# A row buffer of its own for the last but one batch, and copies in larger blocks at the end of the attention stage

## The diff under test

The last but one batch gets a row buffer `srow_late`, which lies over the arena's places of `qs`, `qT`, `ropet` and `kropet`; these places move behind `srow`, ahead of `DOWN_LAST`. Its rows are written once the last scores are computed (`s_mm`), without a wait for the batch before. GpSimd sends two of its choices in the last but one step's third group and the other six behind the schedule. In the last steps ScalarE makes the copies in blocks of two or four at other places. On VectorE `weigh` moves ahead of the residual add in the third group, and `fill_rows` from the fourth group to the end of the third, in all steps; for the two own buffers it stands right behind `weigh`.

```diff
--- before.py
+++ after.py
@@ -88,7 +88,13 @@
             return arena[:, NE * D - used[0]:NE * D - used[0] + n]
 
         srow = carve(TOPK * ROW)
+        region = carve(2 * GH * ROT + ROT + 4 * GH * P)
         DOWN_LAST = (NE * D - used[0]) // D
+        srow_late = region[:, 0:TOPK * ROW]
+        qs = region[:, 0:1024].rearrange("p (a h c) -> p a h c", a=2, h=GH)
+        qT = region[:, 1024:2048].rearrange("p (a h c) -> p a h c", a=2, h=GH)
+        ropet = region[:, 2048:2560].rearrange("p (a h c) -> p a h c", a=2, h=GH)
+        kropet = region[:, 2560:2624]
         wc = carve(NH // 2 * D).rearrange("p (n d) -> p n d", d=D)
         wdq = carve(DK * QC).rearrange("p (k c) -> p k c", k=DK)
         wk = carve(DK * P).rearrange("p (k c) -> p k c", k=DK)
@@ -99,10 +105,6 @@
         ktok = carve(P)
         kT = carve(P)
         kval = carve(LAT)
-        ropet = carve(2 * GH * ROT).rearrange("p (a h c) -> p a h c", a=2, h=GH)
-        kropet = carve(ROT)
-        qs = carve(2 * GH * P).rearrange("p (a h c) -> p a h c", a=2, h=GH)
-        qT = carve(2 * GH * P).rearrange("p (a h c) -> p a h c", a=2, h=GH)
         ex = carve(2 * GH * P).rearrange("p (a h c) -> p a h c", a=2, h=GH)
         eT = carve(2 * GH * P).rearrange("p (a h c) -> p a h c", a=2, h=GH)
         zT = carve(2 * GH * LAT).rearrange("p (a k c) -> p a k c", a=2, k=2)
@@ -175,7 +177,7 @@
         place = short(NE)
         placem = short(NE)
         slot8 = sb("slot8", [P, TOPK])
-        slots = sb("slots", [P, 2, TOPK], I32)
+        slots = sb("slots", [P, 3, TOPK], I32)
 
         cnt = sb("cnt", [NE, 16])
         ntile = sb("ntile", [NE, 1])
@@ -187,7 +189,7 @@
         tabi = sb("tabi", [1, 2, NT + QUAD], I32)
 
         xt = sb("xt", [P, XB, ROW])
-        outrow = [srow.rearrange("p (k r) -> p k r", k=TOPK), xt[:, :, :]]
+        outrow = [srow.rearrange("p (k r) -> p k r", k=TOPK), xt[:, :, :], srow_late.rearrange("p (k r) -> p k r", k=TOPK)]
         tabf = picked[:, :, :].rearrange("p k e -> p (k e)").rearrange("p (m c a) -> p m c a", m=2, c=2)
         xtT = sb("xtT", [P, 2, DK, P])
         act_ = sb("act_", [P, 2, FF])
@@ -267,7 +269,9 @@
 
         def own(b, d):
 
-            return int(isinstance(b, int) and b + d == NB - 1)
+            if not isinstance(b, int) or b + d < NB - 2:
+                return 0
+            return 2 if b + d == NB - 2 else 1
 
         def after(b, d):
 
@@ -382,7 +386,7 @@
                     if isinstance(b, int) and b == 0:
                         sp.wait_ge(S["fold_mm"], NG + 1)
                         sp.wait_ge(S["fold2_mm"], FOLDS)
-                    if not own(b, 0):
+                    if own(b, 0) != 1:
                         sp.dma_start(wgu[:, bass.ds(b * 4, 4), :, :], w_gu[:, bass.ds(b * 4, 4), :, :]).then_inc(S["ld_gu"], 16)
 
                 if isinstance(b, int) and b == NB and g == 1:
@@ -465,7 +469,7 @@
                 passed(pool)
                 for k in choices:
                     nc.gpsimd.indirect_dma_start(rows.ap(), bass.IndirectOffsetOnAxis(ap=slots[:, a, k:k + 1], axis=0),
-                                                 outrow[a][:, k, :], None).then_inc(S["sent_end" if a else "sent"], 16)
+                                                 outrow[a][:, k, :], None).then_inc(S["sent_end" if a == 1 else "sent"], 16)
 
             def step(b, g):
 
@@ -476,8 +480,11 @@
                 if isinstance(b, int) and b == 0:
                     rsqrt(g + 1)
 
+                if isinstance(b, int) and b == NB and g == 2:
+                    send(b, -2, range(2))
+
                 d = -2 if g == 3 else -3
-                if g != 2 and live(b, d) and not own(b, d):
+                if g != 2 and live(b, d) and own(b, d) == 0:
                     some = (4, 4, 0) if isinstance(b, int) and b + d >= NB - 3 else (3, 3, 2)
                     i = (g + 1) % NG
                     if some[i]:
@@ -489,6 +496,7 @@
                     nc.gpsimd.tensor_tensor(rstd[:, bass.ds(at(b, d), 1)], mv2[:, 1:2], mhalf[:, 0:1], ALU.pow).then_inc(S["rstd2_set"], 1)
 
             schedule(pool, step)
+            send(NB, -2, range(2, TOPK))
             send(NB + 1, -2, range(TOPK))
 
 
@@ -533,9 +541,11 @@
                 each = TOPK // PIECES
                 if first == 0:
                     act.wait_ge(S["shift2_set"], after(b, d))
-                    if a or (isinstance(b, int) and b + d == 0):
+                    if a == 1 or (isinstance(b, int) and b + d == 0):
                         act.wait_ge(S["prefilled"], 9 * 16)
-                    if not a:
+                    if a == 2:
+                        act.wait_ge(S["s_mm"][NG - 1], NB)
+                    if a == 0:
                         need(act, S["sent"], at(b, d) * (TOPK * 16))
                 for i in range(first, end):
                     nc.scalar.activation(outrow[a][:, i * each:(i + 1) * each, 0:D],
@@ -558,10 +568,9 @@
                 ending = isinstance(b, int) and b >= NB
                 if not ending and g == 3 and live(b, -2):
                     row_copies(b, -2, 0, 2)
-                late = isinstance(b, int) and b > NB
-                if g == 0 and live(b, -3) and not late:
-                    row_copies(b, -3, 2, 3)
-                if g == 1 and live(b, -3) and not late:
+                if g == 0 and live(b, -3) and own(b, -3) == 0:
+                    row_copies(b, -3, 2, 4 if ending else 3)
+                if g == 1 and live(b, -3) and not ending:
                     row_copies(b, -3, 3, 4)
 
                 if g == 0 and live(b, 0):
@@ -621,9 +630,9 @@
                     act.wait_ge(S["x2T_mm"], after(b, -1))
                     need(act, S["lg_mm"], at(b, -1))
                     nc.scalar.activation(x2T, rowT, ACT.Copy).then_inc(S["x2T_ev"], 1)
-                if ending and g == 3 and live(b, -2) and not own(b, -2):
-                    row_copies(b, -2, 0, PIECES)
-                if ending and g == 0 and own(b, -2):
+                if ending and b == NB and g in (1, 2):
+                    row_copies(b, -2, 2 * (g - 1), 2 * g)
+                if ending and b == NB + 1 and g == 1:
                     row_copies(b, -2, 0, PIECES)
 
                 if g == 2 and live(b, 1) and live(b, 0):
@@ -718,6 +727,8 @@
                 a = own(b, d)
                 if a == 0:
                     need(dve, S["sent"], at(b, d) * (TOPK * 16))
+                if a == 2:
+                    dve.wait_ge(S["s_mm"][NG - 1], NB)
                 if isinstance(b, int) and b + d == 0:
                     dve.wait_ge(S["prefilled"], 9 * 16)
                 V.tensor_scalar(slots[:, a, :], slot8[:, :], -1.0, None, ALU.add).then_inc(S["slots_set"], 1)
@@ -782,6 +793,11 @@
                     V.tensor_tensor(place, ranks, const("base1"), ALU.add).then_inc(S["place_set"], 1)
                     find_slots(b)
 
+                if g == 2 and live(b, -2):
+                    weigh(b)
+                    if own(b, -2):
+                        fill_rows(b)
+
                 d = -1
                 if g == 2 and live(b, d):
                     dve.wait_ge(S["y_mm"], after(b, d))
@@ -802,9 +818,7 @@
                         shifts(g)
                 if isinstance(b, int) and b == 1 and g == 0:
                     shifts(NG)
-                if g == 2 and live(b, -2):
-                    weigh(b)
-                if g == 3 and live(b, -2):
+                if g == 2 and live(b, -2) and not own(b, -2):
                     fill_rows(b)
 
                 if g == 3 and live(b, 1):
```

## The computation

```python
x = x + xattn(layernorm(x), ctx, seg)          # 16 heads, a window mask of 9 keys, softmax
h = layernorm(x).reshape(-1, 256)              # 2048 tokens
top_w, top_idx = top_k(softmax(h @ W_router), 8)
comb = scatter(top_w / sum(top_w))             # [token, expert]
g, u = h @ W_gate[e], h @ W_up[e]              # 96 columns for each expert e
out = sum over e of ((silu(g) * u * comb[:, e]) @ W_down[e])
x = x + out
```

## Where the time went without the edit

| | |
|---|---|
| median of 3 runs | 732.09 us (730.15 to 733.42) |
| profiled execution: time, span | 734.89 us, 732.8 us |
| granted TensorE clock, mean | 0.962 of full speed |
| TensorE busy | 659.0 us (90%) |
| chain that ended last | TensorE 82%, DMA 7%, issue 3%, GpSimd 2% |
| one step of the loop | 20.18 us (a row of VectorE's at 303.23 us, the same at 323.41 us) |
| last batch's rows: first send, last send | 382.14 us, 390.97 us |
| last operation of the table of tiles | 383.23 us |
| first transposes of stage two | 396.05 us |

### Profiler output for the unedited kernel

How to read it: one execution, slowest core, us unless ns; L and a number is a source line. 1 busy time by engine, 2 the same in 40 slices (tenths; PEclk the granted TensorE clock), 3 DMA queues, 4 the chain that set the end, 5 groups by cost and what they waited for, 6 DMA issues and landing times.

```text
span 732.8 us, 14982 instructions
## 1 busy us (share of the span) xinstructions
PE 659.0 (90%) x3963; PEld 520.5 (71%) x3964; DVE 444.4 (61%) x1530; ACT 436.2 (60%) x1563; POOL 379.4 (52%) x419
## 2 busy tenths in 40 slices
PE   4899999999999999999523999999999999999475
PEld 3467767777767777676403988888888898897364
DVE  3466777777777777777560555555555555555165
ACT  2257888888898888888522555555555555554000
POOL 1121355555655555556453666666666666667100
PEclk9999999999999999999955999999999999999798
DMA  9989722223322222222666556556565555531798
GB/s 286 257 191 182 196 99 101 75 91 108 108 101 101 100 94 101 101 93 77 173 201 169 159 160 171 159 164 166 164 165 166 157 162 164 148 95 38 295 424 313
DMA packets 67383, 114.91 MB, mean 157 GB/s; under 512 B 13699, under 2 KB 53083, under 8 KB 64992
## 3 DMA queue, kind: packets, MB, share of 16 engines
q1 hardware_dynamic: 52000, 80.90, 40.2%
q0 software_dynamic: 15360, 33.74, 12.5%
HBM read 70.20 MB, written 52.76 MB: 168 GB/s over the span
## 4 chain that ended last, share of the span: by engine, by line
PE 82%; DMA 7%; issue 3%; POOL 2%; ACT 2%; DVE 2%; SPq 1%; POOLq 0%; DVEq 0%; ACTq 0%
PE pQ L965 9%; PE pE L1091 8%; PE pS L1091 8%; PE pS L981 8%; PE pY L1036 7%; PE pY L1113 6%; PE pM L1113 5%; PE pZ L959 5%; DMA wdn<-parts 4%; PE pT L1046 4%; PE pE L1004 4%; PE pT L1083 3%; PE pQ L1083 3%; POOL rows L467 2%; PE pS L979 2%
## 5 line engine op out<-in xcount | busy, mean ns | idle before, releaser
L500 POOL DMA_INDIRECT parts<-scratch,idt x192 | 188.8, 984 | 99.6 <-issue 80.8
L467 POOL DMA_INDIRECT rows<-wdn,slots x120 | 120.5, 1004 | 61.7 <-issue 32.8
L886 DVE TENSOR_SCALAR idt<-xt,skip 128x1 int32<-128x1 f32 x192 | 41.1, 214 | 141.6 <-ACT act_ L644 141.6
L475 POOL TENSOR_TENSOR wdn<-wdn 128x256 f32<-128x256 f32 x64 | 46.7, 730 | 91.1 <-DVE wdn L751 90.5
L611 ACT ACTIVATE wdn<-pS,wdn 128x128 f32<-128x128 f32 x256 | 90.2, 375 | 0.0
L1091 PE MATMUL pE<-wgu,xtT 128*128 x384 | 79.6, 330 | 0.0
L1091 PE MATMUL pS<-wgu,xtT 128*128 x384 | 78.9, 328 | 0.0
L981 PEld LDWEIGHTS pS<-wdn 128*128 128x128 f32 x512 | 69.1, 196 | 12.0 <-issue 9.9
L965 PE MATMUL pQ<-wdn 96*128 96x512 f32 x128 | 73.7, 658 | 0.4 <-ACT wdn L604 0.4
L639 ACT ACTIVATE xtT<-pQ 128x256 f32<-128x256 f32 x96 | 36.8, 383 | 60.5 <-PE pQ L1083 60.0
L981 PE MATMUL pS<-wdn 128*128 128x128 f32 x512 | 69.1, 279 | 0.0
(11 more groups left out here) (192 smaller groups left out, 1383.4 us busy)
## 6 DMA issues: line engine op xcount, KB each, us to landing
xt<-rows SPq DMA_DIRECT2D x192, 129.0 KB, 2.3
wgu<-in_w_gu SPq DMA_DIRECT2D x16, 768.0 KB
wgu<-parts SPq DMA_DIRECT2D x12, 1024.0 KB, 18.9
rows<-xt SPq DMA_DIRECT2D x8, 1032.0 KB, 9.6
wdn<-parts SPq DMA_DIRECT2D x4, 1024.0 KB, 29.3
parts<-scratch,idt POOLq DMA_INDIRECT x192, 2.8
wdn<-in_w_down SPq DMA_DIRECT2D x7, 384.0 KB, 3.8
wdn<-in_ctx SPq DMA_DIRECT2D x16, 128.0 KB
```

What stands on the lines that cost most here:

```text
L467: nc.gpsimd.indirect_dma_start(rows.ap(), bass.IndirectOffsetOnAxis(ap=slots[:, a, k:k + 1], axis=0), outrow[a][:, k, :], None).then_inc(S ...
L475: nc.gpsimd.tensor_tensor(qs[:, gg % 2, :, LAT:P], ropet[:, 0], ropet[:, 1], ALU.add).then_inc(S["rope_set"][gg], 1)
L500: nc.gpsimd.indirect_dma_start(parts.ap(), bass.IndirectOffsetOnAxis(ap=idt[:, t % XB:t % XB + 1], axis=0), yt[:, p, :], None, bounds_chec ...
```

## Expected

The prediction took TensorE to bound the kernel up to the last batch. It summed 732.1 + 5.3 (loop) - 3.5 (seam) = 733.9 us and named 733.5 us, range 726 to 739 us.

## Timing with the edit

The kernel now needs 0.92% more time.

The changed kernel takes 738.96 us (median of 4 runs, 736.70 to 740.86) against 732.54 us before (median of 4 runs): ratio 1.0092, 95% interval 1.0053 to 1.0130. It is slower by some 6.4 us. The profiled executions show less (span 734.6 against 732.8 us), because the head of the profiled run of before was the longest seen: the first residual add stood at 61.07 us there and between 57.28 and 60.71 us in the six other profiled kernels, in a stretch whose work is the same in all. So the spans are compared stretch by stretch, with the residual adds and the first transposes of stage two as marks.

What follows compares the result with a forecast made beforehand.

Steps and rivals of the forecast that it cites:

- 1.06 - 0.68 = 0.38 us: Loop, each batch: row filling adds 1.06 us to the VectorE path to xrow, the moved weight sum frees 0.68 us.
- The weight sum fits into the idle time ahead of the add: Loop, VectorE: the weight sum's 0.68 us fits in the 0.72 us idle while it waits for y.
- the sends end some 9 us earlier: Seam: with its own buffer the last but one batch skips a wait, so the last row is sent some 9 us earlier.
- The larger load holds the first row tile: Seam: the last down load grows from 864 to 1824 KB, takes 10.9 us, and the first row tile queues behind it.
- Sum: 5.3 lost and 3.5 won: Whole kernel: 732.1 us plus 5.3 lost over 14 batches, minus 3.5 won at the seam, gives 733.9 us.
- 1 us of tail: Seam: 1 us allowed for the first row tile's tail after the load lands, within a gain of 2 to 5 us.

## Review

### Why the prediction was wrong at the seam and near in the loop

The main cause of the measured loss is the row filling on VectorE, moved ahead of the softmax normalisation of the fourth group. With it alone put back the changed kernel took 731.33 us, ratio 0.9977 to the kernel before (0.9957 to 0.9998), where the whole change has 1.0092 (1.0053 to 1.0130): the 14 steps fell from 286.45 to 278.91 us, and the step from 20.52 to 19.92 us. What was left of the loss, 2.0 us, came at the seam, the stretch from the residual add in the step of batch 15 to stage two's first transposes.

1. *In the loop, the path from the residual add to xrow gets 1.06 - 0.68 = 0.38 us longer and TensorE waits for it, 14 times, 5.3 us.* Right that this path gets longer and that TensorE pays for it, 5.3 us forecast and 4.1 measured. The step grew by 0.34 us (20.18 to 20.52), and with the two moves on VectorE alone the kernel before lost the same 4.1 us in these steps and had ratio 1.0067 (1.0040 to 1.0094). The loss was paid in 12 of the 14 intervals between adds: the first two kept their length within 0.04 us, and 12 x 0.34 = 4.1.

2. *The weight sum fits into the idle time ahead of the add and only frees 0.68 us of the 1.06 us.* The place was right: the idle 0.72 us were filled. But it is a gain of its own. Moved alone, it made the kernel before faster, ratio 0.9948 (0.9927 to 0.9969), 0.26 us in each looped step. The prediction took TensorE as just in time there, from a gap of 0.04 us in its chain. It was late: the transposes of xrow, the normalised row that goes to the router, started 0.65 us behind the start of the matmuls ahead of them, and 0.45 us with the weight sum moved. The trace shows the same 0.61 us for those matmuls in both kernels, so the end that it shows covered most of the wait; it is the distance of starts that tells one. The Trainium skill says on the page "Perfetto Trace Analysis", in "Tensor Engine Instruction (MATMUL, LD_WEIGHTS)", that the end is estimated from the size of the instruction. This trace agrees, by the same 0.61 us at starts 0.65 and 0.45 us apart. So neither term was what its move was worth: 0.68 us were credited and 0.26 came, 1.06 us were charged and 20.52 - 19.92 = 0.60 came. The net, 0.38 forecast and 0.34 measured, came near because 0.68 us freed are, by an estimate from these figures, 0.26 of waiting ended and 0.42 of slack, and the row filling's 1.06 us use up that slack first, which leaves 0.64.

3. *At the seam the sends end some 9 us earlier, the down load goes out near 382 us and lands near 392 us, and 3.5 us are won.* This is the step that failed: the seam lost 2.0 us. The load's own time was right (10.9 us forecast, 11.0 us measured), its start was not: it went out at 386.88 us, that is 43.2 us behind the residual add in the step of batch 15, where 382 us would be 38.6. The sum had no term for the reciprocal root of the last batch's variance on GpSimd, nor for a standstill between the sends ahead of it. The trace of the kernel before showed one, 5.04 us of "issue" behind the first send of the last but one batch, where it held only sends. The change sets the first two of these sends ahead of the root, so the root started 5.2 us later (23.05 and not 17.88 us behind that add), and with it routing, table and load: the table ended 3.1 us later, although the last row was sent 5.6 us earlier. With the root alone put ahead of those sends, the seam was 52.69 us long, that is 2.0 us shorter than in the changed kernel and as long as before (52.62). So the late root is only a part of what failed. In that run the load went out 37.8 us behind the add and landed at 48.3, near the forecast (392 us would be 48.6), and still nothing was won: the last batch's rows, sent beside the load, landed 2 us behind it, at 50.3. The prediction let these rows and the load pass each other at no price.

4. *The larger load holds the first row tile.* Right, and it is why 5.4 us of earlier issue for the tile were worth nothing: the tile landed after 9.54 us behind the load, after 2.12 us in the kernel before, and after 2.09 us when the same load was issued ahead of the last of the eight paced loads. The Trainium skill says on the page "DMA: Bandwidth & Descriptors", in "Queues, rings and completion order", that a DMA engine takes a ring's descriptors in order. The trace agrees: the tile, on the load's own queue, came out behind it. But the load has a second price that the prediction left out. In both runs in which it went out while the last batch's rows were still being sent, the last row took 7.1 to 7.2 us to land, and 2.7 us before the change, 2.9 us after it. With the root put ahead, no packet of the rows' queue started between 385 and 389 us, though the load was on another queue and the first send that had to wait had gone out at 383.32 us. By the same section of the Trainium skill, a DMA engine goes round among the queues for which it has work. These 4 us don't show that, and the measurement decides; why the rows stood still stays open.

5. *Sum: 5.3 lost and 3.5 won.* Measured by stretches, 4.1 lost and another 2.0 lost. So 738.96 us came out, just inside the upper edge of the range from 726 to 739 us, where 733.5 us was named. The 3.5 was high by its own terms too: a load at 382 us, 10.9 us for it and 1 us of tail make 393.9, some 2 us ahead of the first transposes before (396.05).

What stays open besides is the cause of GpSimd's standstill. In all seven profiled kernels it came between the first and the second send of the last but one batch, with the root ahead of the first of these sends or behind the second, 4.3 to 5.5 us long. In six the profile names no releaser; in the seventh it names a copy of ScalarE's that the program doesn't wait for there. No run isolates it. Why the head, ahead of the first residual add, differs by up to 3.8 us between profiled runs stays open too.

### What to carry to other kernels

When small operations move on an engine that is not the bottleneck, look for the next operation behind them that the bottleneck waits for: the same six operations, 1 us in all, cost nothing that shows behind the score minimum (with the weight sum moved away, a step was 19.92 us long with them, and the first one, which fills no rows, as well) and 0.6 us in each looped step ahead of the normalisation. Read a wait of TensorE by the distance between starts, held against another step or kernel, not by the gap that the chain leaves. Ahead of a small operation on the critical path nothing should stand on its engine that can wait, as the two sends ahead of the root here. And a buffer that shares its place with later weights has to be paid where these weights are loaded: here 960 KB more came behind the table, and their transfer held either the first row tile or the last rows.

### What the runs showed of the hardware

GpSimd stood still for 4.3 to 5.5 us once in this stretch, in each of the seven kernels, at a place where the program has no wait: in the changed kernel VectorE, ScalarE and TensorE had nothing to do from 361.5 to 365.8 us but wait for it. And a load of 1824 KB on one queue held up the indirect row sends on another: the last of them landed after 7.1 to 7.2 us, where 2.7 us were measured without a load beside it, and for 4 us of the load no packet of the rows started at all.
